# Attention with longer PV turns, first scores inside the V products, and Wo's first quarter in four pieces

### Which function is being tuned?

```python
q = rope(x @ Wq)   # 32 heads of 64
k = rope(x @ Wk)   # 8 heads, each used by 4 query heads
v = x @ Wv
probs = softmax(causal(q @ k.T / 8))
x = layernorm(x + (probs @ v) @ Wo)
gate, up = silu(x @ dq(Wg).T), x @ dq(Wu).T     # 5632 hidden, dq: (int - 128) * scale
x = layernorm(x + (gate * up) @ dq(Wd).T)
```

### Which lines change?

The tables of steps are dealt out anew: PV groups of one turn stand next to each other more often (a pair changes turn four times instead of six), one half of the next Q projection stands in step 1, and the Wo halves are in steps 3 to 14. The scores of units 0 to 3 of the first pair are issued between the last V products, with their exponentials between the copies of V. The waits for the last copy of V move to the first PV group and the first Q half. Wo's first quarter is loaded in four pieces of 512 KB, each when its slot of the ring of Q weights, or the scratch, comes free; the other quarters in one piece each. On VectorE two masks change places with a normalization and a rotary step.

```diff
--- before.py
+++ after.py
@@ -60,15 +60,19 @@
 
 
 
-PV_AT = {0: (0, (8, 9, 10, 11, 12, 13)), 1: (0, (14, 15, 16, 17)), 2: (1, (15, 16, 17)), 7: (0, (0, 1, 2)),
-         8: (1, (0, 1, 2, 3, 4)), 9: (0, (3, 4)), 14: (0, (5, 6, 7)), 15: (1, (5, 6, 7, 8)),
-         16: (1, (9, 10, 11, 12, 13, 14))}
-
-
-Q_AT = {3: (0, 4), 4: (4, 8), 5: (8, 12), 6: (12, 16), 10: (16, 21), 11: (21, 25), 12: (25, 28), 13: (28, 32)}
-
-
-WO_AT = {5: (0, 4), 6: (4, 8), 10: (8, 12), 11: (12, 16), 12: (16, 20), 13: (20, 24), 14: (24, 26), 17: (26, 30)}
+PV_AT = {0: (0, (8, 9, 10, 11, 12, 13, 14)), 1: (0, (15, 16, 17)), 2: (1, (16, 17)), 7: (1, (0, 1, 2, 3, 4)),
+         8: (0, (0, 1, 2)), 9: (0, (3, 4)), 14: (0, (5, 6, 7)), 15: (1, (5, 6, 7, 8, 9)),
+         16: (1, (10, 11, 12, 13, 14, 15))}
+
+
+Q_AT = {1: (0, 1), 3: (1, 5), 4: (5, 8), 5: (8, 12), 6: (12, 16), 9: (16, 18), 10: (18, 21), 11: (21, 25),
+        12: (25, 29), 13: (29, 32)}
+
+
+WO_AT = {3: (0, 4), 4: (4, 7), 5: (7, 11), 6: (11, 12), 9: (12, 14), 10: (14, 17), 11: (17, 21), 12: (21, 25),
+         13: (25, 28), 14: (28, 30)}
+
+EARLY = 4
 
 
 def _pv_order():
@@ -178,9 +182,8 @@
         Xb = at("Xb", L_, ND * NO, BF16)
 
 
-        Woa = [at(f"Woa{i}", o, 12 * 512, BF16) for i, o in enumerate((L_ + 4 * KB, K_, V_, E_))]
-        Wob = [at(f"Wob{i}", o, 4 * 512, BF16)
-               for i, o in enumerate((L_ + 24 * KB, K_ + 12 * KB, V_ + 12 * KB, E_ + 12 * KB))]
+        Wo0 = [at(f"Wo0{i}", L_ + o * KB, 4 * 512, BF16) for i, o in enumerate((8, 12, 4, 24))]
+        Wo = [None] + [at(f"Wo{i + 1}", o, ND * 512, BF16) for i, o in enumerate((K_, V_, E_))]
         Wg = [at(f"Wg{i}", o, 2048, BF16) for i, o in enumerate((T_, T_ + 8 * KB, K_))]
         Wu = [at(f"Wu{i}", o + 4 * KB, 2048, BF16) for i, o in enumerate((T_, T_ + 8 * KB, K_))]
         Wd = [at(f"Wd{i}", (O_ + i * 4 * KB) if i < 8 else E_ + (i - 8) * 4 * KB, 2048, BF16)
@@ -204,7 +207,7 @@
         s_wq = [sem(f"wq{i}") for i in range(3)]
         s_xt = [sem(f"xt{i}") for i in range(4)]
         s_wo = [sem(f"wo{i}") for i in range(4)]
-        s_wob = [sem(f"wob{i}") for i in range(4)]
+        s_wo0 = [sem(f"wo0{i}") for i in range(4)]
         s_wg = [sem(f"wg{i}") for i in range(3)]
         s_wu = [sem(f"wu{i}") for i in range(3)]
         s_wd = [sem(f"wd{i}") for i in range(GRP)]
@@ -284,6 +287,9 @@
                 else:
                     t.wait_ge(s_t1, 16 + tt - 2 + 1)
                 pe_v(t, 3, tt, (6, 7, 4, 5)[tt], range(16)).then_inc(s_v, 1)
+                if 1 <= tt < 3:
+                    pe_scores(t, 0, 2 * tt - 2)
+                    pe_scores(t, 0, 2 * tt - 1)
 
         def act_kv(a):
             a.wait_ge(s_one, 1)
@@ -293,6 +299,9 @@
                 src = Bk[bank][:].rearrange("p (g e c) -> p g e c", e=2, c=64)
                 dst = Vst[:, kc * 768:(kc + 1) * 768].rearrange("p (g e c) -> p g e c", e=3, c=64)
                 a.copy(dst[:, :, 0:3:2, :], src).then_inc(s_vcp, 1)
+                if 13 <= kc < 15:
+                    act_exp(a, 2 * kc - 26)
+                    act_exp(a, 2 * kc - 25)
 
 
         def dve_rope_in(v, r, src, cos, w):
@@ -368,6 +377,9 @@
                     t.wait_ge(s_e, n + 1)
                     if parts:
                         t.wait_ge(s_m, NM * p + MASKED.index(u) + 1)
+                if pos == 0:
+                    t.wait_ge(s_vcp, 16)
+                    t.wait_ge(s_one, 2)
                 if pos == PV_FIRST[p, b] and p + b >= 1:
                     t.wait_ge(s_norm, 2 * p + b)
                 for kc, lo, o, w in segs:
@@ -396,7 +408,9 @@
         def pe_q_step(t, p, lo, hi):
             if lo == 0:
                 t.wait_ge(s_wq[p % 3], 16 * (p // 3 + 1))
-                if p >= 2:
+                if p == 1:
+                    t.wait_ge(s_vcp, 16)
+                else:
                     t.wait_ge(s_t1, 16 + 2 * p)
             for n in range(lo, hi):
                 if n == 16:
@@ -410,11 +424,10 @@
         def pe_wo_half(t, n):
             turn, dc = n // 15, n % 15
             if n == 0:
-                t.wait_ge(s_wo[0], 16)
                 t.wait_ge(s_t1, 48)
-                t.wait_ge(s_norm, 28)
-            if n == 12:
-                t.wait_ge(s_wob[0], 16)
+                t.wait_ge(s_norm, 27)
+            if n < 15 and n % 4 == 0:
+                t.wait_ge(s_wo0[n // 4], 16)
             if n == 14:
                 t.wait_ge(s_norm, 29)
             if n == 15:
@@ -428,11 +441,9 @@
                 mm.then_inc(s_wh, 1)
 
         def pe_attn(t):
-            t.wait_ge(s_vcp, 16)
-            t.wait_ge(s_one, 2)
             for p in range(NP + 1):
                 for u in range(NU):
-                    if p < NP:
+                    if p < NP and NU * p + u >= EARLY:
                         pe_scores(t, p, u)
                     if u in PV_AT:
                         turn, units = PV_AT[u]
@@ -445,15 +456,16 @@
                         for n in range(*WO_AT[u]):
                             pe_wo_half(t, n)
 
+        def act_exp(a, n):
+            a.wait_ge(s_s, n + 1)
+            if n >= R:
+                a.wait_ge(s_pv, PV_UNIT[(n - R) // NU, (n - R) % NU])
+            a.activation(ExpT[n % R][:], Ps[n % 2][:],
+                         AF.Exp, bias=np.float32(EXPB), scale=np.float32(0.125)).then_inc(s_e, 1)
+
         def act_attn(a):
-            for p in range(NP):
-                for u in range(NU):
-                    n = NU * p + u
-                    a.wait_ge(s_s, n + 1)
-                    if n >= R:
-                        a.wait_ge(s_pv, PV_UNIT[(n - R) // NU, (n - R) % NU])
-                    a.activation(ExpT[n % R][:], Ps[n % 2][:],
-                                 AF.Exp, bias=np.float32(EXPB), scale=np.float32(0.125)).then_inc(s_e, 1)
+            for n in range(EARLY, NU * NP):
+                act_exp(a, n)
 
         def dve_mask(v, p, u):
             parts = UNITS[u][2]
@@ -490,19 +502,19 @@
             v.tensor_copy(Vst[:, 0:768].rearrange("p (g e c) -> p g e c", e=3, c=64)[:, :, 1, :],
                           Msk[:, 128:192].unsqueeze(1).to_broadcast([128, 4, 64])).then_inc(s_one, 1)
             for p in range(NP):
+                dve_mask(v, p, 1)
                 if p >= 1:
                     dve_norm(v, p - 1, 1)
-                for u in (1, 3, 4):
-                    dve_mask(v, p, u)
+                dve_mask(v, p, 3)
+                dve_mask(v, p, 4)
                 dve_norm(v, p, 0)
                 if p < NP - 1:
                     dve_q_in(v, p + 1, 0, Pq[0][:])
                 dve_mask(v, p, 14)
                 if p < NP - 1:
                     dve_q_out(v, p + 1, 0)
+                    dve_q_in(v, p + 1, 1, Pq[1][:])
                 dve_mask(v, p, 16)
-                if p < NP - 1:
-                    dve_q_in(v, p + 1, 1, Pq[1][:])
                 dve_mask(v, p, 17)
                 if p < NP - 1:
                     dve_q_out(v, p + 1, 1)
@@ -524,7 +536,9 @@
                 mm.then_inc(s_tp, 1)
 
         def wo_rows(fq, dc):
-            return Woa[fq][:, dc * 512:(dc + 1) * 512] if dc < 12 else Wob[fq][:, (dc - 12) * 512:(dc - 11) * 512]
+            if fq == 0:
+                return Wo0[dc // 4][:, dc % 4 * 512:(dc % 4 + 1) * 512]
+            return Wo[fq][:, dc * 512:(dc + 1) * 512]
 
         def pe_wo_tile(t, fq, tt, dcs):
             for dc in dcs:
@@ -536,9 +550,8 @@
             t.wait_ge(s_const, 32)
             for k in range(32):
                 fq, tt = k // 8, k % 8
-                if tt == 0:
+                if tt == 0 and fq >= 1:
                     t.wait_ge(s_wo[fq], 16)
-                    t.wait_ge(s_wob[fq], 16)
                 if k == 0:
                     t.wait_ge(s_norm, 31)
                     t.wait_ge(s_wh, 2)
@@ -786,17 +799,17 @@
                 if p >= 3:
                     g.wait_ge(s_q, 2 * (p - 2))
                 g.dma_start(Wq[p % 3][:], wq_d[p]).then_inc(s_wq[p % 3], 16)
-            g.wait_ge(s_q, 32)
-            g.dma_start(Woa[0][:], wo_d[0, :, 0:12 * 512]).then_inc(s_wo[0], 16)
-            g.wait_ge(s_rd, 48)
-            g.dma_start(Wob[0][:], wo_d[0, :, 12 * 512:]).then_inc(s_wob[0], 16)
+            for i in range(4):
+                if i < 3:
+                    g.wait_ge(s_q, 28 + 2 * i)
+                else:
+                    g.wait_ge(s_rd, 48)
+                g.dma_start(Wo0[i][:], wo_d[0, :, i * 2048:(i + 1) * 2048]).then_inc(s_wo0[i], 16)
             g.wait_ge(s_s, NU * NP)
-            g.dma_start(Woa[1][:], wo_d[1, :, 0:12 * 512]).then_inc(s_wo[1], 16)
-            g.dma_start(Wob[1][:], wo_d[1, :, 12 * 512:]).then_inc(s_wob[1], 16)
+            g.dma_start(Wo[1][:], wo_d[1]).then_inc(s_wo[1], 16)
             g.wait_ge(s_pv, len(PV_ORDER))
             for fq in (2, 3):
-                g.dma_start(Woa[fq][:], wo_d[fq, :, 0:12 * 512]).then_inc(s_wo[fq], 16)
-                g.dma_start(Wob[fq][:], wo_d[fq, :, 12 * 512:]).then_inc(s_wob[fq], 16)
```

(4 more changed lines are left out.)

### What did one profiled run look like?

How to read it: one execution, slowest core, us unless ns; L and a number is a source line. 1 busy time by engine, 2 the same in 40 slices (tenths; PEclk the granted TensorE clock), 3 DMA queues, 4 the chain that set the end, 5 groups by cost and what they waited for, 6 DMA issues and landing times.

```text
span 1498.2 us, 23174 instructions; the slowest of 8 cores (1493.1 to 1498.2 us)
## 1 busy us (share of the span) xinstructions
PE 1458.8 (97%) x8702; PEld 696.6 (46%) x8702; DVE 687.1 (46%) x1167; ACT 402.5 (27%) x436; POOL 110.6 (7%) x198
## 2 busy tenths in 40 slices
PE   5899999999989999999999999999999999999997
PEld 2344555555544445444444444444444444444443
DVE  0354677777764455322354221454222354222387
ACT  0101999999972025100000010000101000010022
POOL 7000000000001000201000111000011000110000
PEclk9999999999999999999999999999999999999999
DMA  9970121111149920877303777402777502767123
GB/s 141 182 117 15 30 30 28 24 25 29 16 69 252 196 47 15 131 122 112 57 1 52 118 116 111 69 1 43 121 110 109 82 1 41 113 108 120 29 103 123
DMA packets 40715, 120.13 MB, mean 80 GB/s; under 512 B 3872, under 2 KB 12192, under 8 KB 39072
## 3 DMA queue, kind: packets, MB, share of 16 engines
q0 software_dynamic: 33568, 98.68, 42.6%
q1 hardware_dynamic: 7040, 19.97, 4.0%
HBM read 208.91 MB, written 8.39 MB: 145 GB/s over the span
## 4 chain that ended last, share of the span: by engine, by line
PE 89%; DVE 4%; DMA 3%; issue 1%; POOL 1%; ACT 0%; DVEq 0%; ACTq 0%; POOLq 0%
PE Bk L637 41%; PE Bk L671 15%; PE Po L378 9%; PE Bk L531 7%; PE Pq L391 7%; PE Ps L354 4%; PE Bk L232 3%; PE Bk L225 3%; DMA Xf<-x 2%; DVE X L733 2%; DVE Tmp L730 1%; DMA Woa<-wo 1%; DVE Stat L586 1%; PE Bk L425 1%; PE Pt L522 0%
## 5 line engine op out<-in xcount | busy, mean ns | idle before, releaser
L637 PE MATMUL Bk<-Xb,Wg 128*128 128x512 bf16 x1408 | 318.3, 379 | 0.0
L637 PE MATMUL Bk<-Xb,Wu 128*128 128x512 bf16 x1408 | 318.3, 379 | 0.0
L671 PE MATMUL Bk<-Wd,At 128*128 128x512 bf16 x1408 | 304.5, 379 | 0.0
L455 ACT ACTIVATE ExpT<-Ps 128x1024 bf16<-128x1024 f32 x288 | 284.6, 1023 | 35.2 <-PE Ps L354 24.1
L701 DVE SCALAR_TENSOR_TENSOR At<-Bk,Su,Gs 128x512 bf16<-128x512 f32 x88 | 66.1, 751 | 440.3 <-PE Bk L637 437.3
L681 ACT ACTIVATE Gs<-Bk,Sg 128x512 bf16<-128x512 f32 x88 | 60.5, 687 | 763.3 <-PE Bk L637 763.3
L671 PEld LDWEIGHTS Bk<-Wd,At 128*128 128x128 bf16 x1408 | 137.7, 98 | 166.2
L637 PEld LDWEIGHTS Bk<-Xb,Wu 128*128 128x128 bf16 x1408 | 137.7, 98 | 166.0
L637 PEld LDWEIGHTS Bk<-Xb,Wg 128*128 128x128 bf16 x1408 | 137.5, 98 | 165.8
L378 PE MATMUL Po<-ExpT,Vst 64*128 64x512 bf16 (+3 forms) x1536 | 152.1, 324 | 0.4 <-DVE AoT L483 0.3
L730 DVE TENSOR_TENSOR Tmp<-Bk,SdB 128x512 f32<-128x512 f32 x128 | 88.2, 689 | 89.2 <-PE Bk L671 89.0
(11 more groups left out here) (72 smaller groups left out, 753.9 us busy)
## 6 DMA issues: line engine op xcount, KB each, us to landing
Wg<-wg POOLq DMA_DIRECT2D x44, 512.0 KB, 10.5
Wu<-wu POOLq DMA_DIRECT2D x44, 512.0 KB, 12.7
Wd<-wd POOLq DMA_DIRECT2D x44, 512.0 KB, 6.8
Wq<-wq POOLq DMA_DIRECT2D x16, 512.0 KB, 6.2
X<-xt SPq DMA_DIRECT2D x4, 2048.0 KB, 27.2
out<-X SPq DMA_DIRECT2D x7, 1024.0 KB, 3.9
Xf<-x POOLq DMA_DIRECT2D x12, 512.0 KB, 53.4
Woa<-wo POOLq DMA_DIRECT2D x4, 1536.0 KB, 20.8
```

The source lines that it names most:

```text
L455: a.activation(ExpT[n % R][:], Ps[n % 2][:], AF.Exp, bias=np.float32(EXPB), scale=np.float32(0.125)).then_inc(s_e, 1)
L637: mm = t.matmul(out[:], w[:, dc * 128:(dc + 1) * 128], Xb[:, dc * NO + th * 512: dc * NO + (th + 1) * 512], start=(dc == 0), stop=(dc == 15))
L671: mm = t.matmul(Bk[4 + k % 4][:], At[s][:, tt * 128:(tt + 1) * 128], Wd[s][:, fq * 512:(fq + 1) * 512], start=(s == 0), stop=(s == GRP - 1))
```

### How fast was the old version?

| what | value |
|---|---|
| time, median of 3 | 1502.24 us (1501.71 to 1741.54) |
| profiled execution: its time | 1499.78 us |
| profiled execution: span of the slowest core | 1498.2 us (cores 1493.1 to 1498.2) |
| PE busy | 1458.8 us (97%) |
| VectorE busy | 687.1 us (46%) |
| ScalarE busy | 402.5 us (27%) |
| chain that ended last, by engine | PE 89%, DVE 4%, DMA 3%, issue 1%, POOL 1% |
| PE waiting for the copies of V, then for exponentials (whole attention) | 1.1 us, then 2.6 us |
| PE waiting for the first piece of Wo | 4.0 us |

### Faster or slower?

The changed kernel takes 1491.76 us (median of 6 runs) against 1502.03 us for the kernel before on the same chip: 10.3 us less. The profiled execution took 1490.25 us; the cores' spans are 1487.7 to 1488.7 us, where those of before spread over 5 us.

The account below looks back on a forecast made before the run. PE was taken to bound the kernel, its order of issue setting the time in attention. Gains of 3.5 + 4.9 - 1 + 1.5 = 8.9 us gave 1493.3 us, range 1488.5 to 1499.5.

Parts of the forecast that it names:

- The start: Start of attention, from the V products to the first PV group: 6.3 us instead of 9.9, about 3.5 us less.
- The last pair: End of attention: the gap to the next PV group falls from 10.42 to 4.63 us; 4.9 us less in all.
- four halves of the Wo product, 0.86 us: End of attention: four Wo halves would be done later instead, taking 0.86 us off the gain there.
- The 1 us that was to be given back: End of attention: Wo's second quarter is needed sooner behind the loads of X, costing 1 us.
- The pairs: Attention's repeated rounds: fewer exposed waits at PV groups, about 0.1 us less per round, 1.5 us in all.
- three changes of turn, two saved and one covered: Within each pair: two waits of PV groups go and one more is covered, 0.1 us each beyond the scores' work.
- The feared other side: Normalizations stall every pair by 0.4 us more, Wo's second quarter comes late and the clock drops: 1506 us.

### Why was the prediction right, and where it was not?

The main cause: the change took two idle spots of TensorE away, one at the start of attention and one in its last pair, with the half clock that followed them (after the first on five of the eight cores, after the second on seven). Run alone, the early scores brought 3.1 us and the loading and placing of Wo 7.0 us; both together, with the old tables of turns, 9.7 us of the measured 10.0. Dealing out the work in longer turns, the first thing that the change names, brought nothing that its own run could show (1.1 us less, ratio 0.9992, interval 0.9981 to 1.0003).

- The start, forecast at 3.5 us less, was right: the first PV group starts 3.52 us earlier on core 0. On the three cores that kept their clock there the gain is smaller (8.1 to 8.2 us of path before, 6.2 after), but the slowest core sets the time. The forecast added up the path there, a wait for the last copy of V, 16 Q halves and eight units of scores, to 6.3 us; it measured 6.2 (5.14 us from the V products to the first PV group, and 1.08 us of scores inside the V products).
- The last pair, forecast at 4.9 us less, was mis-sized. The time between the two PV blocks, from the scores after one to the start of the other, fell from 10.42 to 4.56 us, as forecast. But the prediction took four halves of the Wo product, 0.86 us, off the gain, as work done later. The step that failed is this count: the new gap holds 12 halves where the old one held 8, so four are done earlier and the 0.86 us belong to the gain. On core 0, from step 14 of pair 14 to the rest of the Wo product, this part is 6.94 us (33.78 against 26.84 us).
- The 1 us that was to be given back, since Wo's second quarter is needed sooner behind the loads of X, was not: from the first full Wo product to the first gate matmul it is 109.4 us in both kernels, with no wait for Wo or X.
- The pairs, forecast at 0.1 us each and 1.5 us in all, gave 0.20 us over fourteen and a half pairs on core 0. A pair is two gaps, in which VectorE normalizes a block before PV may write its banks again, and two stretches of PV work. The forecast set 0.3 us for three changes of turn, two saved and one covered, against 0.22 us for a Q half that moves out of a gap, where VectorE sets the length anyway. That sum holds in the quickest pairs: the gaps are 4.63 us before and after, and the stretches 2.73 and 7.34 us instead of 2.93 and 7.23, 0.09 us less. What the forecast took for granted is that the stretches stay as even as they were. On seven of eight cores before, they had the same length in every pair; in the changed kernel they take 2.73 to 2.89 and 7.34 to 7.49 us on all eight, which on the mean gives the 0.09 us back. Most of the long stretch's extra is at step 0's scores, which take up to 0.68 us to the next PV group instead of 0.52, in every second pair.
- That the normalization bounds the gaps is shown, and so is by how little: with two of its three transposes left out the gaps were 4.46 and 4.53 us, fourteen pairs took 267.1 to 267.4 us instead of 272.0 to 272.4, and the kernel 6.0 us less. What the moved half costs is shown as well: with it put back into the gap, fourteen pairs took 270.6 to 271.0 us on all cores, 0.10 us a pair less, not 0.22, since where it stood it had hidden 0.1 us of a change of turn.
- The feared other side, a stall of 0.4 us more in every pair, did not come: a gap stays at 4.63 us with one half less in it, because the normalization, and not that half, sets its length.

So the total came out near (8.9 forecast, 10.0 measured, 10.66 on core 0 up to the rest of the Wo product) in part by luck, for three errors partly cancel: 2 us too little for the last pair, 1 us for a loss that was not there, 1.3 us too much for the pairs.

Left open: why the old tables run on some cores at 19.54 us a pair and on others at 19.44 (six of eight cores with the early scores alone, three of eight with the Wo part as well, one of eight before the change, none with the Wo part alone). In the slower rhythm step 0's scores take 0.56 to 0.68 us to the next PV group in every pair instead of a constant 0.52. The new tables do not remove this: their quickest pairs take 19.33 us, and the same delay stands in every second one. What delays the scores was not tried.

### What carries over to other kernels?

An engine that looks full (97% busy over the kernel) can still be paced by another engine's chain that closes once per round: look for a stretch of the same length to the hundredth in every round, and ask which chain has that length. Then ask how far below it the engine's own work lies, for that is all a shorter chain can give in that stretch: 0.17 and 0.10 us here. Work inside such a stretch is free up to that slack; moved out, it costs its time less what it hides in its new place (0.10 of 0.22 us here). And price an idle spot with the clock behind it: here the spots at the two ends of a stage gave about 10 us, the new order of its fifteen like rounds 0.2.

### What did the runs show of the hardware?

The same idle spot costs one core its clock and not another. In the kernel before, cores 0 and 2 idle alike at the start of attention (1.07, 1.05 and 0.52 us), and the other six within 0.03 us of it, but for core 5, which is slow already at the third idle. Windows of cores 0 and 2 (columns: stretch and us, busy us of each engine with instructions, granted clock of PE, DMA share, GB/s):

```profile
core 0: us, PE busy (x) PEld busy (x) DVE busy (x) ACT busy (x) POOL busy (x), PEclk, DMA share, GB/s
141.00:146.30 5.30, 2.67 (x19) 0.96 (x19) 0.26 (x1) 2.88 (x4) 0.00 (x0) 1.00 0.00 0
146.30:150.10 3.80, 3.80 (x26) 1.93 (x24) 0.75 (x3) 2.50 (x3) 0.00 (x0) 0.55 0.02 4
```

```profile
core 2: us, PE busy (x) PEld busy (x) DVE busy (x) ACT busy (x) POOL busy (x), PEclk, DMA share, GB/s
141.00:146.30 5.30, 2.66 (x19) 0.96 (x19) 0.24 (x1) 2.87 (x4) 0.00 (x0) 1.00 0.00 0
146.30:150.10 3.80, 3.80 (x42) 2.18 (x40) 0.76 (x3) 3.70 (x5) 0.00 (x0) 1.00 0.02 4
```

After the same 2.7 us of busy time in 5.3 us, core 0 runs on at a granted clock of 0.55 on the mean, most of the time at the lower level of 1.2 GHz, and does 26 matmuls where core 2 does 42 at 1.00. It cost core 0 1.7 us (9.86 against 8.17 us to the first PV group). In the last pair the idle time ahead of the first Wo half was 3.98 us on core 0, and the next eight matmuls took 1.89 us; on core 4 it was 2.78 us, and they took 1.89 us too; on core 6 alone, with 2.27 us, they took 1.04 us. In the changed kernel the clock stays at 1.00 at both spots, with 0.8 us of idle time left at the first and 0.3 us at the second. The Trainium skill ("TensorE: Matmul & The Clock Gate", Part 1) says that the gate watches the engine's activity on a beat of its own, that does not begin with the kernel's work; no trace here shows that beat, but cores 0 and 2 above agree with it. Since the time is that of the slowest of eight cores, such a spot costs its full price as soon as one core in eight draws it. The cores now also end closer together: over the executions behind the medians, their spans differ by 3.5 to 7.7 us for the kernel before and by 1.0 to 4.4 us for the changed one. The 1.0 us of the profiled execution is the least of these.

The piece of Wo that was waited for on core 0, 1.5 MB, took 12.7 us to land, 432.34 to about 445; the four pieces of 512 KB took 5.1 us each by the median, and three of them are issued at 389.8, 409.3 and 428.6 us, 46 to 7 us ahead of the first Wo half at 435.96.
